# Expert stages on eight cores: the second block's routing weights turned and spread later in TensorE's queue, and the first block's sum added between two weighings

### What is the reference?

```python
topk_idx, topk_w = _router(x2, gate_w, bias_e)          # top 4 of 16 experts, from 2 of 4 groups
combine = jnp.zeros((T, 16)).at[rows, topk_idx].add(topk_w)
def body(acc, inp):
    wu, wd, cw = inp
    y = relu2(x2 @ wu.T) @ wd.T
    return (acc + cw[:, None] * y, None)
routed, _ = jax.lax.scan(body, jnp.zeros_like(x2), (up_w, down_w, combine.T))
shared = relu2(x2 @ shared_up.T) @ shared_down.T
out = routed + shared                                   # x = x + out, then LayerNorm and attention b
```

### Which lines change?

On TensorE the turning of the second block's weights goes from ahead of the first block's chunk products to behind their third, the spreads start two chunks later, and the last two of them go between the first products of the second block. On VectorE the first block's sum is added after the sixth weighing of the second block, not after the eighth. No operation is added or left out.

```diff
+WEIGHTS_TURN, WEIGHTS_FROM = 2, 4
+WEIGHTS_AFTER = ROUTED - (CHUNKS - WEIGHTS_FROM)
...
             assert next(routing, "ended") == "ended"
-            for c in range(ROUTED):
+            for c in range(ROUTED - WEIGHTS_AFTER):
                 f.weigh(dve, 1, c)
             f.add(dve, 0)
+            for c in range(ROUTED - WEIGHTS_AFTER, ROUTED):
+                f.weigh(dve, 1, c)
             normalize_z(statistics_z(0), 0)
             f.add(dve, 1, 0)
...
-            f.turn_weights(pe, 1)
             for i in range(CHUNKS):
                 f.into_y(pe, 0, i)
-                if i >= 2:
-                    f.weights_on_rows(pe, 1, i - 2)
+                if i == WEIGHTS_TURN:
+                    f.turn_weights(pe, 1)
+                if i >= WEIGHTS_FROM:
+                    f.weights_on_rows(pe, 1, i - WEIGHTS_FROM)
             for i in range(CHUNKS):
                 f.into_y(pe, 1, i, 0)
+                if i < WEIGHTS_AFTER:
+                    f.weights_on_rows(pe, 1, ROUTED - WEIGHTS_AFTER + i)
             for i in range(CHUNKS):
                 f.into_y(pe, 1, i, 1)
```

### Where does the old version spend its time?

The page is one execution under the profiler, slowest core; times in us unless marked ns, Lnnn a source line. Parts: engine busy times, 40 slices in busy tenths (PEclk is TensorE's granted clock), DMA queues, the critical chain, the costliest instruction groups (busy, mean ns, idle before and its releaser), DMA issues. The chain is left out here.

```text
span 345.9 us, 4509 instructions; the slowest of 8 cores (337.5 to 345.9 us)
## 1 busy us (share of the span) xinstructions
PE 315.1 (91%) x1451; PEld 130.5 (38%) x1451; DVE 236.5 (68%) x536; ACT 242.6 (70%) x313; POOL 123.2 (36%) x119
## 2 busy tenths in 40 slices
PE   5896599998799999999899999999999799889995
PEld 2353112222132232231222332333353798654465
DVE  3695767763666676678877878796379477856733
ACT  2561789996699999998999998898378202611760
POOL 0151656656346556444344334334144102000000
PEclk9675589999899999999999999999999899989999
DMA  6566689672010000010000000010000000000001
GB/s 133 144 138 151 184 182 317 175 209 87 30 32 1 30 32 14 17 32 30 1 32 30 0 32 30 1 31 2 0 0 2 0 2 1 0 2 0 2 2 30
DMA packets 17786, 18.51 MB, mean 54 GB/s; under 512 B 2401, under 2 KB 14178, under 8 KB 17762
## 3 DMA queue, kind: packets, MB, share of 16 engines
q1 hardware_dynamic: 17762, 18.21, 19.5%
HBM read 13.23 MB, written 4.98 MB: 53 GB/s over the span
## 5 line engine op out<-in xcount | busy, mean ns | idle before, releaser
L683 POOL TENSOR_TENSOR r_m<-r_m,r_l 128x512 f32<-128x512 f32 x64 | 81.7, 1276 | 104.4 <-ACT r_l L823 104.4
L823 ACT ACTIVATE r_l<-r_l 128x1536 f32<-128x1536 f32 (+2 forms) x65 | 94.5, 1456 | 0.0
L846 DVE COPY r_m<-ps_second 128x512 f32<-128x512 f32 x64 | 44.3, 691 | 42.8 <-PE ps_second L710 38.5
L742 PE MATMUL ps_g<-r_m,kv 128*64 128x512 f32 x256 | 70.1, 626 | 0.0
L742 PE MATMUL ps_g<-r_l,kv 128*64 128x512 f32 x256 | 70.1, 626 | 0.0
L808 ACT ACTIVATE r_l<-ps_l 128x1024 f32<-128x1024 f32 x64 | 64.5, 1008 | 1.0 <-PE ps_l L710 1.0
L814 ACT ACTIVATE r_l<-r_l 128x512 f32<-128x512 f32 x64 | 40.3, 629 | 24.7 <-DVE r_l L854 24.6
L885 DVE TENSOR_TENSOR r_m<-r_l,ps_first 128x512 f32<-128x512 f32 x64 | 43.7, 683 | 6.1 <-ACT r_l L823 6.0
L854 DVE TENSOR_TENSOR r_l<-r_m,ps_first 128x512 f32<-128x512 f32 x64 | 44.0, 687 | 2.2
L710 PE MATMUL ps_first<-qk_st 64*128 64x512 bf16 x64 | 25.5, 398 | 12.9 <-DVE r_m L885 5.5
L710 PEld LDWEIGHTS ps_first<-qk_st 64*128 64x128 bf16 x64 | 5.9, 93 | 66.5 <-issue 65.2
(11 more groups left out here) (167 smaller groups left out, 321.8 us busy)
## 6 DMA issues: line engine op xcount, KB each, us to landing
rq_rep<-rq_scr SPq DMA_DIRECT2D x16, 256.0 KB, 3.3
qk_st<-qk_scr SPq DMA_DIRECT2D x3, 512.0 KB, 8.2
qk_scr<-parts SPq DMA_DIRECT2D x2, 672.0 KB, 4.8
qk_st<-qk_scr SPq DMA_DIRECT2D x1, 1024.0 KB, 7.6
qk_st<-qk_scr SPq DMA_DIRECT2D x6, 128.0 KB, 2.3
qk_st<-qk_scr SPq DMA_DIRECT2D x3, 256.0 KB, 4.3
qk_scr<-parts SPq DMA_DIRECT2D x2, 384.0 KB, 8.6
qk_scr<-parts SPq DMA_DIRECT2D x3, 224.0 KB, 5.7
```

The source lines that it names most:

```text
L683: nc.gpsimd.tensor_tensor(r, r, product[:, k % L_SLOTS, :], ALU.mult).then_inc(first_inverted, 1)
L742: last = nc.tensor.matmul(ps_g[a * KV:(a + 1) * KV, n % 2, :], kv[:, hp, a, j, :], r[:, a, :], start=j == 0, stop=j == SEQ_TILES - 1)
L823: nc.scalar.activation(r, r, ACT.Exp, scale=-1.0).then_inc(inverted, 1)
L846: nc.vector.tensor_copy(r_m[:, k % M_SLOTS, 0, :], ps_second[:]).then_inc(second_copied, 1)
```

### How long did it take before?

| What | Before |
|---|---|
| time, median of 3 runs (lowest, highest) | 346.66 us (343.5, 349.72) |
| the profiled execution: its own time, and the span of its slowest core (core 6) | 347.71 us, 345.9 us |
| spans of the 8 cores | 337.5 to 345.9 us |
| busy: PE, DVE, ACT, POOL | 315.1, 236.5, 242.6, 123.2 us |
| chunk products L1282 into b_ps_y, 128x128 f32 | x200, 27.2 us, mean 288 ns |
| weighings L1162, 128x512 f32 | x24, 16.4 us, mean 687 ns; 16.4 us idle before them, 16.3 of it for PE b_ps_w L1270 |

### Faster or slower?

Faster: a run takes 1.1% less time than it did.

| What | Before | After |
|---|---|---|
| time, median of 14 runs each | 347.05 us | 342.70 us |
| ratio after / before, 95% interval | | 0.9889 [0.9850, 0.9928] |
| the profiled execution: its own time, span of its slowest core | 347.71, 345.9 us | 343.75, 342.0 us |
| spans of the 8 cores | 337.5 to 345.9 us | 335.0 to 342.0 us |
| weights written to the second block's last sum, each core | 25.0 us on six, 26.6 us on two | 23.0 us on all eight |

The ratio takes off 1.1%, 0.0111 x 346.7 = 3.8 us, with 2.5 to 5.2 us inside the interval. The last two rows are read from each core's own timeline: from the start of the last write into f_wparts (L1152, after L1156) to the start of the second block's last sum (L1169, after L1173), and from there to the end of the span. I call the first of them *the stretch*.

What follows compares the result with a forecast made beforehand. TensorE's queue was taken to set the pace around the change. Wait 2.3 us plus clock 1.4 us gave 3.7 us, less 0.3 us for VectorE: about 3.4 us, 346.7 to 343.3 us, range 340.2 to 346.3 us.

Steps and rivals of the forecast that it cites:

- The wait of 2.3 us goes.: TensorE before turning the second block's weights: three ready chunk products fill the 2.27 us idle time, gaining 2.3 us.
- And 1.4 us of clock with it.: TensorE's 24 chunk instructions after the pause: 4.53 us at mean clock 0.79 become about 3.15 us, gaining 1.4 us.
- VectorE's lag costs 0.3 us at the last sum.: VectorE's later normalising uses 1.0 of 1.2 us slack before z's turning; 0.3 us off for a short wait.
- VectorE's part: VectorE's first-block sum, moved ahead of two weighings: the forecast sum held no gain for it.
- The way to end slower: VectorE's later weighings delay TensorE's second-half products or z's turning, a new pause lowers the clock: 348.7 us; over 2% slower 0.02.

### Why the prediction came out nearly right, and which of its steps did not

The main cause: before, TensorE stood idle for 2.27 us until VectorE had written the second block's routing weights, though chunk products with finished inputs stood behind the turning in its queue. With three of them ahead of the turning there is no wait, and the time from the written weights to the last sum before the second attention falls from 25.0 to 23.0 us on every core on which the clock had held, and from 26.6 to 23.0 us where it had fallen behind the pause. With the reordering on TensorE alone it was 23.3 us on all cores, with the reordering on VectorE alone 25.1 us or more, and with only one chunk ahead 24.6 us, with 1.39 us of the wait left. All of it lies on the path to the end: the time behind that sum has the same two values, 47.8 and 49.0 us, in both kernels.

How the gain of the slowest core divides between the wait and the clock is less certain than the timelines. With the wait left as it was and ten matmuls of no use put into it, so that only the clock was held up, the time of the slowest core, averaged over the executions under 352 us, was 2.2 us below that of the kernel before (standard error 0.4); for the whole change it was 2.9 us (0.5). Averaged over all cores the two gains are 1.0 and 2.3 us. So the removed wait shows in the times as 0.7 us (0.5) or 1.4 us (0.3) and not as the 2.0 us that the timelines give on each core; no run explains the difference.

*The time.* The prediction said 343.3 us, a gain of 3.4 us; measured were 342.7 us and a ratio of 0.9889, 3.8 us. The sum behind it was too simple on two points, and one of them held because it was read on the slowest core.

*"The wait of 2.3 us goes."* It did, on all cores. The first chunk products end just as the weights come, as was said.

*"And 1.4 us of clock with it."* This is the step that has a gap: the prediction took the lowered clock of one core in one execution as a fixed term. In that execution it was there on core 5 and core 6 alone, where the same 24 chunk instructions took 4.5 us and not 2.90, so 1.6 us where it fell and nothing on the other six cores. The size was a little low because the prediction reckoned three times the 1.05 us of 8 instructions, 3.15 us, where 24 in a row take 2.90. That the pause causes it was right: with ten matmuls of no use in the pause, no core's clock fell, and the time from the weights to the last sum was 25.0 us on all eight. The metric is the slowest core, and a core on which the clock fell is likelier to be it: over 41 executions of the kernel before, the slowest core had a mean clock of 0.952, all cores 0.959. So on the profiled slowest core the change took away 26.63 - 23.01 = 3.6 us, close to the 3.4 us forecast, while the mean over all cores fell by 2.3 us only. That the term fitted the metric as it stood was in part luck: the profiled execution, at 347.7 us, was slower than the median, and its slowest core was one of the two with the fall. On the levels of the clock the Trainium skill, "TensorE: Matmul & The Clock Gate", section "Part 1: The HAM clock gate", says that the activity gate has the half and the full rate and nothing between. The trace agrees: windows inside one level show 0.50 and 1.00, and the 0.79 of the window from 271 to 279 us that the prediction used is a mean over both.

*"VectorE's lag costs 0.3 us at the last sum."* The size was near, the place was wrong. The prediction reckoned that VectorE would use 1.0 of the 1.2 us between the finished normalised z and its turning on TensorE. It used 0.6: z was complete at 284.86 and was turned from 285.43. TensorE's lead, against a core of the kernel before with a full clock, was 2.5 us when it turned z (15.5 us behind the written weights, 18.0 before), and the turning did not wait. The next step did: ScalarE had to compute the second block's first rstd, which waits for VectorE, before it copied the turned z for TensorE's next product, and TensorE's idle time there rose from 0.23 to 0.72 us. With the two exchanged in ScalarE's order it was 0.23 us again, and the time from the weights to the last sum 22.5 us. The Trainium skill, "TensorE: Matmul & The Clock Gate", section "Architectural detail: the array is 16× 32×32, not 1× 128×128", calls ScalarE's queue strictly first in, first out. The trace agrees: z was turned by 286.03 and its copy began at 286.58, after the rstd that stood ahead of it had started at 286.47.

*VectorE's part.* The prediction gave the earlier sum no share. It has one, through the same copy: without it TensorE's idle time there is 0.99 us, and the time from the weights to the last sum is 0.28 us longer. Without the new order on TensorE it brings nothing (ratio 1.0055, interval [0.9998, 1.0112]).

*The way to end slower.* It did not come about: in two profiles of the change no core's clock fell between the weights and the last sum, and TensorE's one wait there is the 0.72 us before the copied z.

*What stays open.* Behind the last sum the clock falls on some cores again, for 1.2 us more to the end. It fell on 6 of 8 cores in the profile of the kernel before and on 5 of 16 in two profiles of the change; on 15 of 24 cores of the three kernels that keep the turning in front, and on 7 of 40 of those that move it back. This would account for a few tenths to about half a microsecond of the mean, for instance where the kernel with the weights turned behind one chunk gained 1.8 us in the mean over all cores, though from the weights to the last sum it is 0.4 us shorter where the clock had held and 2.0 us where it had fallen. No run isolated why the fall gets rarer.

### What carries over to other kernels?

When an engine with an in-order queue waits for a slow chain of another engine, look for work behind the wait whose inputs are done, and put as much of it ahead as the wait is long: here one 0.9 us chunk took 0.4 us off the time from the weights to the last sum, and three chunks 2.0 us. Then follow the lead downstream, engine by engine: the first place where it is lost is an instruction of a third engine that stands behind one that waits (here one exchange on ScalarE gave another 0.5 us). And before a lowered clock goes into a sum, look at the same rows on the other cores: what the slowest core shows may be its own. The metric may feel it all the same, so measure it with a kernel that holds the clock and changes nothing else (here 2.2 us in the slowest core's time, 1.0 us in the mean over all cores).

### What was not expected of the hardware?

The same instructions with the same pause ahead of them lost the clock on some cores and not on others of one execution: 2 of 8 with the 2.27 us pause in the kernel before, 5 of 8 with only VectorE's order changed. On core 6 TensorE was idle from 268.2 to 270.5 and the clock was still full there; it stood at 0.50 in the window from 271.1 to 274.3, in the middle of uninterrupted work, and at 1.00 from 274.6. So there the fall comes after the pause, and the work behind it pays. On the seven cores where it fell, it began between 0.3 us before and 1.5 us after the end of the pause. With a pause of 1.39 us in the same place it fell on 0 of 8 cores. Late in the kernel the change's core 0 shows the same two levels in one busy stretch, which is worth 1.2 us against the core 1 of the same execution, whose clock held:

```profile
304.20:307.40 3.20, 2.98 (x9) 1.26 (x9) 2.82 (x14) 0.50 (x2) 0.00 (x0) 0.50 0.00 0
307.60:311.00 3.40, 3.40 (x18) 1.53 (x16) 3.08 (x17) 0.00 (x0) 0.00 (x0) 1.00 0.00 0
```
